# First pipeline of a two-layer gated attention kernel: other routing group sizes, another row scatter schedule, twelve row buffers

**Profiler page.** One profiled execution on the slowest core, in us unless ns is written; L12 is line 12 of the kernel. 1 busy time (PEld: TensorE's weight loads), 2 busy tenths in 40 slices (PEclk: granted clock), 3 DMA queues, 4 the chain that ended last, 5 costly groups with the idle time before them and its releaser, 6 DMA issues.

```text
span 1816.1 us, 50179 instructions
## 1 busy us (share of the span) xinstructions
PE 1585.4 (87%) x20035; PEld 1204.7 (66%) x20035; DVE 1185.3 (65%) x2955; ACT 991.7 (55%) x1855; POOL 696.2 (38%) x573
## 2 busy tenths in 40 slices
PE   5999999993999999679999999999999999996444
PEld 3777777772677777557777777777777767774222
DVE  5788888974311211277789888878888777776432
ACT  3877777741333333145566666665666665564222
POOL 2336666765000000276555444444444333331000
PEclk9999999975999999889999999999999999999555
DMA  9999920012344454211000000000000000000000
GB/s 286 398 387 377 372 75 25 30 34 86 125 148 148 148 148 148 68 39 27 20 17 20 17 21 21 20 20 23 19 20 22 14 11 14 11 11 7 6 6 12
DMA packets 86884, 154.25 MB, mean 85 GB/s; under 512 B 10448, under 2 KB 33104, under 8 KB 86416
## 3 DMA queue, kind: packets, MB, share of 16 engines
q1 hardware_dynamic: 74352, 123.85, 20.5%
q0 software_dynamic: 11312, 27.02, 4.6%
q10 hardware_dynamic: 1008, 0.40, 0.1%
HBM read 57.64 MB, written 93.59 MB: 83 GB/s over the span
## 4 chain that ended last, share of the span: by engine, by line
PE 27%; ACT 11%; DVE 10%; issue 9%; POOL 1%; ACTq 0%; DMA 0%; DVEq 0%; POOLq 0%
PE L1psY L1110 5%; PE L1psM L1159 4%; PE L1psT L1151 4%; PE L1psY L1117 3%; PE L1psS L1128 3%; ACT L1KT L1244 3%; DVE L1am L1507 2%; ACT L1qT L1300 2%; DVE L1sc L1453 2%; DVE L1top L1460 2%; PE L1psF L1174 2%; ACT L1hs L1289 2%; ACT L1OT L1270 2%; PE L1psY L1102 1%; PE L1psF L1181 1%
## 5 line engine op out<-in xcount | busy, mean ns | idle before, releaser
L1576 POOL TENSOR_TENSOR L1sc<-L1sc,L1rden 128x1024 f32<-128x1024 f32 x64 | 133.7, 2089 | 244.9 <-DVE L1rden L1469 244.8
L911 ACT ACTIVATE GhT<-GpsH,Gwx 128x512 f32<-128x512 f32 x156 | 107.2, 687 | 189.8 <-PE GpsH L887 189.3
L1571 POOL TENSOR_TENSOR L1sc<-L1sc,L1top 128x1024 f32<-128x1024 f32 x64 | 121.8, 1904 | 196.3 <-DVE L1top L1460 196.3
L788 POOL TENSOR_TENSOR L0sc<-L0sc,L0top 128x1024 f32<-128x1024 f32 x64 | 121.6, 1900 | 150.8 <-DVE L0top L546 150.7
L1110 PEld LDWEIGHTS L1psY<-L1xnT,L1WQ 128*128 128x128 f32 x1024 | 125.1, 193 | 79.2 <-ACT L1xnT L1239 74.9
L927 DVE TENSOR_TENSOR Gyg<-GpsY,Gwx 128x512 f32<-128x512 f32 x39 | 27.0, 691 | 228.1 <-PE GpsY L894 228.1
L1110 PE MATMUL L1psY<-L1xnT,L1WQ 128*128 128x128 f32 x1024 | 148.9, 289 | 30.6 <-ACT L1xnT L1239 30.6
L1294 ACT ACTIVATE L1z<-L1psF,L1nround,L1scl 128x512 f32<-128x512 f32 x64 | 49.7, 777 | 229.8 <-DVE L1scl L1515 229.8
L894 PEld LDWEIGHTS GpsY<-Gwx,GhT 128*128 128x128 f32 x1248 | 145.3, 192 | 17.7 <-issue 17.7
L1102 PE MATMUL L1psY<-L1cx,L1WK 128*128 128x128 f32 x1024 | 136.9, 278 | 10.2 <-DMA L1cx<-in_ctxT 10.2
L894 PE MATMUL GpsY<-Gwx,GhT 128*128 128x128 f32 x1248 | 145.6, 275 | 0.0
(11 more groups left out here) (233 smaller groups left out, 3760.5 us busy)
## 6 DMA issues: line engine op xcount, KB each, us to landing
rows_in<-L0zero SPq DMA_DIRECT2D x1, 34560.0 KB, 95.1
rows_out<-L0zero SPq DMA_DIRECT2D x1, 34560.0 KB, 196.0
Gwx<-in_experts SPq DMA_DIRECT2D x39, 579.0 KB, 4.3
Gxg<-rows_in SPq DMA_DIRECT2D x39, 256.0 KB, 4.4
rows_out<-Gyg POOLq DMA_DIRECT2D x39, 256.0 KB, 4.4
L1cx<-in_ctxT SPq DMA_DIRECT2D x64, 64.0 KB, 1.9
out<-X SPq DMA_DIRECT2D x64, 64.0 KB, 1.7
L0ctxT<-in_ctxT SPq DMA_DIRECT2D x1, 2560.0 KB, 19.5
```

The costliest lines, as they stand in the source:

```text
L788: nc.gpsimd.tensor_tensor(sc[:, t % 4, :, :], sc[:, t % 4, :, :], top[:, t % 2, :].unsqueeze(2).broadcast_to([P, H, S]), ALU.subtract).the ...
L1571: nc.gpsimd.tensor_tensor(sc[:, t % SR, :, :], sc[:, t % SR, :, :], broad(top[:, t % 2, :]), ALU.subtract).then_inc(s["shifted"], 1)
L1576: nc.gpsimd.tensor_tensor(sc[:, t % SR, :, :], sc[:, t % SR, :, :], broad(rden[:, t % 2, :]), ALU.mult).then_inc(s["probs_ready"], 1)
```

**Timings so far.**

| what | value |
|---|---|
| time, median of 3 | 1816.82 us (1816.34 to 1817.51) |
| profiled execution, its own time | 1817.72 us |
| its span | 1816.1 us |
| mean granted TensorE clock | 0.931 |
| TensorE matmul busy | 1585.4 us (87%) |
| VectorE busy | 1185.3 us (65%) |
| ScalarE busy | 991.7 us (55%) |
| GpSimd busy | 696.2 us (38%) |
| first pipeline, to its last row scatter | about the first 441 us |

**Computes.**

```python
x = x + tanh(g_xattn[0]) * L0_xattn(layernorm(x), ctx, ctx)     # 16 heads of 8
# L0_ffn: 8 experts, every token goes to its best 2
logits = ln(layernorm(x)) @ router_w.T + router_b
topw, topi = top_k(softmax(logits), 2)                          # then normalised
x = x + tanh(g_ffn[0]) * sum_e gates[:, e] * expert_e(ln(layernorm(x)))
x = x + tanh(g_xattn[1]) * L1_xattn(layernorm(x), ctx, ctx)     # 16 heads of 64
x = x + tanh(g_ffn[1]) * L1_ffn(layernorm(x))                   # quantised, with a convolution
```

**Patch.** The routing groups get other sizes: the first group of eight becomes two of four, and the groups of six go. The last groups (of four and two tiles, after tile 47) do their small operations in five steps instead of seven. The row scatters are handed out by a credit that grows by 1.25 tiles per step (2 from step 67 on, 4 from step 72 on), is kept when no tile waits, and is capped at 4 tiles. There are twelve row buffers instead of eight.

```diff
-        SIZES = [8] * 5 + [6, 6, 4, 4, 2, 2]
+        SIZES = [4, 4, 8, 8, 8, 8, 8, 4, 4, 4, 2, 2]
...
-        XR = 8
+        XR = 12
...
-        R_RAW, R_RANK, R_SEL = 4, 6, 7
-        STEPS = NT + LO + R_SEL + 4
-
-        def step_of(r, phase):
-            return LAST[r] + LO + phase
+        SLOW = [range(6 * p, 6 * p + 6) for p in range(7)]
+        FAST = [range(0, 12), range(12, 18), range(18, 34), range(34, 36), range(36, 41)]
+        PHASES = [SLOW if SIZES[r] == 8 or r < 2 else FAST for r in range(NR)]
+
+        def phase_of(r, op):
+            return next(p for p, ops in enumerate(PHASES[r]) if op in ops) + 1
+
+        RAW, RANK, SEL = ([LAST[r] + LO + phase_of(r, op) for r in range(NR)] for op in (18, 35, 36))
+        STEPS = SEL[-1] + 4
...
         sent = [[] for _ in range(STEPS)]
-        for r in range(NR):
-            for t in range(FIRST[r], LAST[r] + 1):
-                k = step_of(r, R_SEL) + 1
-                while len(sent[k]) >= (1 if k < 56 else 2) or any(sent[k + 1:]):
-                    k += 1
-                sent[k].append(t)
+        credit, waiting = 0.0, []
+        for k in range(STEPS):
+            for r in range(NR):
+                if SEL[r] + 1 == k:
+                    waiting.extend(range(FIRST[r], LAST[r] + 1))
+            credit = min(credit + (1.25 if k < NT + LS else 2.0 if k < NT + LO else 4.0), 4.0)
+            while waiting and credit >= 1.0:
+                sent[k].append(waiting.pop(0))
+                credit -= 1.0
...
             def routes(k, j):
                 for r in range(NR):
-                    phase = k - step_of(r, 0)
-                    if 1 <= phase <= R_SEL:
-                        route(r, 6 * (phase - 1) + j)
+                    phase = k - LAST[r] - LO - 1
+                    if 0 <= phase < len(PHASES[r]):
+                        ops = PHASES[r][phase]
+                        for i in ops:
+                            if (i - ops[0]) * 6 // len(ops) == j:
+                                route(r, i)
...
             for w in range(XR):
-                pool.wait_ge(out[w], 32 * (NT // XR))
+                pool.wait_ge(out[w], 32 * ((NT - w + XR - 1) // XR))
```

More of the change, by code:

```diff
@@ L206, in raws_until @@
         def raws_until(k):
-            return sum(step_of(r, R_RAW) <= k for r in range(NR))
+            return sum(RAW[r] <= k for r in range(NR))
         def sels_until(k):
-            return sum(step_of(r, R_SEL) <= k for r in range(NR))
+            return sum(SEL[r] <= k for r in range(NR))
         def route_job(k):
-            return LO <= k < NT + LL or any(k == step_of(r, R_RANK) for r in range(NR))
+            return LO <= k < NT + LL or k in RANK
         def route_jobs(k):
@@ L361, in route @@
                 for r in range(NR):
-                    if k == step_of(r, R_RANK):
+                    if k == RANK[r]:
                         n = SIZES[r]
@@ L585, in route @@
                 elif i == 36 or i == 37:
-                    dve.wait_ge(s["route_ps"], route_jobs(step_of(r, R_SEL) - 1))
+                    dve.wait_ge(s["route_ps"], route_jobs(SEL[r] - 1))
                 elif i in (38, 39):
@@ L615, in route @@
                 elif i == 18:
-                    dve.wait_ge(s["route_ps"], route_jobs(step_of(r, R_RAW) - 1))
+                    dve.wait_ge(s["route_ps"], route_jobs(RAW[r] - 1))
                     c = raw_at + 64 * (r % 2)
```

**After the run.** Slower: a run takes 1.1% more time than it did.

The changed kernel takes 1837.51 us (median of 7 runs, 1832.15 to 1840.82) against 1816.95 us before (8 runs, 1813.24 to 1823.59): the ratio is 1.011, 95% interval 1.0092 to 1.0129. It is slower by about 20 us, outside the predicted range of 1820 to 1836 us.

A forecast was written before the change was run, and what follows sets the result against it. In the first pipeline TensorE was taken to bound up to the last shift, GpSimd's scatters after it. Terms -4.5 + 13 + 5 - 2 = +11.5 us gave about 1828.5 us, range 1820 to 1836 us.

The forecast's parts named there:

- the side: Whole kernel: slower, chance 0.85, against 0.06 for the same and 0.09 for faster.
- the tail: After the last shift of the first pipeline: 17 tiles left, not 18; 2.5 us less work, about 2 us less waiting, -4.5 us.
- the first scatter: Front of the first pipeline: moved from step 23 to 19, GpSimd stands until the zeros land at 132.9 us; 13 us lost.
- five bursts: Between groups, saved credit releases four tiles at once: GpSimd 6.6 us over a step against 5.6 us slack; +5 us.
- the pairs that go: Steps 56 to 63 of the first pipeline: sending no pairs of tiles per step there gives back about 2 us.
- the late shift: GpSimd's shift behind the first four scattered tiles: due at 124.4 us, begins at 143.1, late by 18.7 us.
- the slack: From a shift's end to TensorE's transpose: 4.3 us before the exponential plus 1.3 us more, 5.6 us of lateness absorbed.

**Why the prediction was right on the side and wrong on the size.**

The forecast was slower by 11.5 us, from four terms: -4.5 us in the tail, +13 us where the first scatter meets the zeros, +5 us for five bursts, -2 us for the pairs that go.

**Main cause, the first scatter.** The changed kernel reaches its first scatter at step 19, while the large DMA that fills `rows_in` with zeros lands at about 132.8 us. GpSimd stood 6.01 us for it, then issued eight indirect DMAs of 1.26 us, and the next shift began at 142.82 us. TensorE waited 7.21 us. With nothing changed but that no scatter goes before step 23, the ratio fell from 1.011 to 1.0041, with intervals that don't overlap: 12.5 of the 20 us, against 13 forecast. The mechanism was forecast too, down to the start of the late shift (143.1 forecast, 142.82 measured) and the slack, the lateness of a shift that TensorE doesn't feel (5.6 us forecast; the shift was 12.3 us late within its trace and TensorE stood for 7.2, so 5.1). That the number was met is partly luck, because the forecast left out a term and had no late start. The term is TensorE's clock. After its standstill the rows show 1.2 GHz for 12 us, and tile 16 lost 12.5 us on tile 13 where the wait is 7.2: about 5.3 us go with the clock. Against the kernel before, tile 16's new x came 17.7 us late in the trace, and the other 5.2 us were there already by tile 13: TensorE's transposes came up to full speed between 53 and 59 us in this trace, and by 43 us in that of before. The zeros land at nearly the same time (131.1 to 134.2 us in the three traces that show it) whenever a run reaches step 19, so a run that starts late should wait less for them; the runs neither show nor exclude that the late start costs nothing for this reason.

**Wait or burst.** The wait alone, put into the kernel before at step 19, cost 0.12% (interval -0.11% to 0.36%); with the scatters at step 19 but one tile per step, starting there cost 0.29% more than starting at step 23; with four tiles behind the wait it was 0.69%. The intervals of the small ones overlap, so their order isn't shown. In the traces TensorE stood 3.77 us with the wait alone and 7.21 us with the eight DMAs behind it. So the wait alone can break through the slack, and the DMAs behind it make the standstill longer; how the 12.5 us divide between the two isn't shown.

**The bursts.** Forecast +5 us for five bursts of four tiles; behind the first scatter the schedule has six, at steps 23, 31, 39, 47, 55 and 63. The stretch with the first four of them lost 3.3 us in the trace of the kernel that holds its scatters back (some 1.4 us of that in a dip of the clock), and 1.6 us between tile 16 and tile 49 in the changed kernel. A shift 6.5 us late is nearly hidden by the slack: TensorE waited 0.62 us for it. So they cost 0.4 to 0.8 us each and not 1, but the one at step 63 comes where VectorE is full, and it cost more: with the scatters held back and seven steps for all groups, the step that ends with tile 58 took 8.5 us with that burst, and 5.2 us with one tile per step.

**The failed step, the tail and the pairs.** This is where the forecast went wrong by most. Apart from the first scatter it had the change gain 1.5 us (+5 - 4.5 - 2); with the first scatter held back to step 23, 0.41% were lost, 7.4 us. In the trace of the changed kernel the way from tile 49 to the experts took 3.4 us more than before, where the forecast had 6.5 us less (tail and pairs), and it divides so:

- The forecast gave back 2 us because the pairs of tiles that the old schedule sends from step 56 on go. From tile 49 to tile 57 the changed kernel won 2.2 us, as forecast.
- It lost 3.9 us on the very next tile, 58, for which the forecast had nothing. There TensorE stood 2.59 us for the shift that the burst at step 63 had put off:

```profile
405.23 1.97 PE L339 MATMUL L0psP<-ident,L0sc 128*128 128x128 f32 x8 [2.59 <-ACT L0sc L457]
```

- The clock fell there, but no more than before: in the kernel before it fell at nearly the same place, too, and read 0.50 from 385 to 440 us. Another 1.5 us went up to the end of the last shift.
- The tail, from the last shift to the last scatter, was forecast 4.5 us shorter, with 17 tiles in place of 18 and these ready some steps earlier. It took 49.6 us instead of 50.1. 18 tiles were left, as before, since the scatter of step 66 stands behind the last shift, and 36 x 1.26 = 45.4 us is what they take at the least. And the waiting wasn't less by 2 us: GpSimd had waited four times for rows before, 5.8 us together (lines below), and now stood once for 4.42 us at 438 us, until the rows of the group that ends with tile 59 were ready, whose four tiles are all released at once. The kernel before:

```profile
391.69 0.98 POOL L794 DMA_INDIRECT rows_in<-L0xr,slot  x1 [1.05 <-DVE L0xr L696]
397.47 0.96 POOL L794 DMA_INDIRECT rows_in<-L0xr,slot  x1 [1.01 <-DVE L0xr L696]
403.25 0.96 POOL L794 DMA_INDIRECT rows_in<-L0xr,slot  x1 [1.04 <-DVE L0xr L696]
410.72 0.96 POOL L794 DMA_INDIRECT rows_in<-L0xr,slot  x1 [2.73 <-DVE L0xr L696]
```

- The last 0.8 us lie between the last scatter and the first load for the experts.

The waiting in the tail isn't a fixed sum either. With the tail's schedule untouched and only the wait for the zeros moved to step 19, the tail took 46.0 us in its trace, where TensorE's clock was up for 14 us of it. With one tile per step and seven steps for all groups it took 45.8 us.

**The shorter phases.** The forecast counted them as a gain. With five steps, 16 of a group's small operations run in a row, 3.6 us of the 5.6 us of a step, and TensorE waits for the maxima and divisions behind them (4.15 us at tile 58 with one tile per step). With one tile per step and seven steps for all groups in place of five, the ratio fell from 1.0056 to 1.0025, with intervals that overlap, and the stretch from tile 49 to the experts from 120.0 to 109.1 us in the traces, of which 5.7 us go with a dip of the clock that isn't explained. With the bursts left in and the scatters held back, seven steps brought 0.09%, which isn't told apart from nothing. So a cost of the shorter phases is seen in the traces at tile 58, and not shown in the times. The chain of operations isn't shorter for having fewer steps; the gaps in which the other work ran are gone.

**What stays open.** With the scatters held back and seven steps for all, 0.32% (0.06% to 0.59%) are left; with one tile per step in place of the bursts 0.25% (0.03% to 0.47%), though only the group sizes and the twelve buffers are then left of the change. So the times don't show what the bursts cost, and what the group sizes or the buffers cost wasn't tried alone. Nor is it settled why TensorE's clock came up later at the start (tile 0's new x at 62 to 63 us, in place of 57 to 58) in four of the six traces with the new group sizes and in neither with the old ones; the runs can't tell chance from the change.

**What to carry to other kernels.**

When work is moved earlier, look for what it waits on in absolute time: a large transfer that lands late is no wait where it was, and stops an in-order queue, with everything behind it, where it is now. When an engine has slack of about one step, price a delay as what is left over the slack, and then add the clock that TensorE loses after it has stood; two delays in the same step add up before the slack is taken off, so a small one behind a large one costs its full length. A serial chain of small operations is cheap while it is spread between the large ones; put into one step it can delay whatever comes after it in that engine's order.

**What the runs showed of the hardware.**

TensorE's granted clock fell to 1.2 GHz in waits of 3.77 and 7.21 us in which it did nothing, and stayed there for 11 and 12 us after they ended, although TensorE was then busy without a break; after a wait of 0.62 us the transposes still took 1.09 us. The Trainium skill, "TensorE: Matmul & The Clock Gate", section "Why this matters for your kernels", warns of idle gaps between bursts of matmuls for this reason; the trace agrees that the two longer gaps cost clock. Idleness isn't all: in the kernel with seven steps and the old scatter rule the clock was 0.82 of full speed from 118 to 144 us, where TensorE was busy for 25.7 of 26 us. Nothing of the change but the smaller first routing groups had acted by then: the first scatter went out at 153 us. The traces of the kernels with one tile per step and five steps have 14 us at half clock behind tile 49, with TensorE busy. Such dips are a part of the spread between runs, and a trace has to be searched for them before a difference between two places is put down to an edit.

VectorE and GpSimd got into each other's way. In the changed kernel a small operation of VectorE that otherwise takes 0.19 us took 2.25 us, and ended with GpSimd's shift:

```profile
406.24 2.25 DVE L647 SCALAR_TENSOR_TENSOR L0other<-L0logits,L0m 128x32 f32<-128x32 f32 x1
406.53 1.91 POOL L798 TENSOR_TENSOR L0sc<-L0sc,L0top 128x1024 f32<-128x1024 f32 x1
...
408.53 0.19 DVE L649 SCALAR_TENSOR_TENSOR L0other<-L0other,L0rank 128x32 f32<-128x32 f32 x1
```

The Trainium skill, "SBUF — State Buffer", section "Who interferes with whom", says that the two share a pair of ports, held by one of them for a whole instruction, and that an operation of VectorE with two inputs in SBUF contends with one of GpSimd that reads SBUF. The trace agrees: the operation of VectorE reads two tiles of SBUF, and ended 0.05 us after GpSimd's, though it is shown to start 0.29 us before it. The kernel before has two such operations as well, of 1.83 us at 373 us and of 2.44 us at 379 us, so this isn't a cost of the change alone. In the changed kernel it fell into the row of small operations ahead of the maxima for the last shift, and is a part of what was lost there.
